# Forty one-expert tiles written out, all experts read ahead, gathers six tiles ahead

## What was changed

TensorE, ScalarE and VectorE run the forty tiles as straight code, with constants for addresses of tiles and for semaphores. TensorE reads all forty experts into registers: 16 before the table's products, 24 behind them. For that VectorE computes `owner` right behind the tiles' ends, ahead of the one-hot products and no longer behind them. GpSimd gathers 6 tiles ahead.

```diff
@@ -58,7 +58,8 @@
 
 NS = 2 * B * N // P + E
 RING = 8
-AHEAD = 10
+OWNERS = 8
+AHEAD = 6
 NTAB = 2 * P + E + 16 + P + NS + TILES + NS
 
 
@@ -761,15 +762,14 @@
             act.wait_ge(ld_k, 16 * 4)
             act.sem_inc(g_ok, 4)
             act.wait_ge(own_done, 1)
-            with act.Fori(0, NS // RING) as it:
-                for j in range(RING):
-                    e = act.value_load(owner[0:1, bass.ds(it * RING + j, 1)], min_val=0, max_val=E - 1)
-                    act.wait_ge(up_ps, it * RING + (j + 5))
-                    act.wait_ge(dn_ps, it * RING + (j + 1))
-                    for pt in range(PT):
-                        last = nc.scalar.activation(G[j % 4][:, pt, :], ps[:, j % 4, P * pt:P * (pt + 1)], ACT.Gelu_apprx_tanh,
-                                                    bias=b1s[:, bass.ds(e, 1), pt])
-                    last.then_inc(g_ok, 1)
+            for s in range(NS):
+                e = act.value_load(owner[0:1, s:s + 1], min_val=0, max_val=E - 1)
+                act.wait_ge(up_ps, s + 5)
+                act.wait_ge(dn_ps, s + 1)
+                for pt in range(PT):
+                    last = nc.scalar.activation(G[s % 4][:, pt, :], ps[:, s % 4, P * pt:P * (pt + 1)], ACT.Gelu_apprx_tanh,
+                                                bias=b1s[:, bass.ds(e, 1), pt])
+                last.then_inc(g_ok, 1)
             act.wait_ge(w_ready, 1)
             for c in range(CH):
                 act.wait_ge(ld_pair[c], 16)
@@ -1048,6 +1048,10 @@
                                          tab[:, None, T_THR:T_THR + 16].to_broadcast([P, E, 16]), ALU.is_gt))
             link(nc.vector.tensor_reduce(out=n_tiles, in_=above, axis=AX.X, op=ALU.add))
             link(nc.vector.tensor_tensor_scan(t_ends, n_tiles, n_tiles, 0.0, ALU.add, ALU.bypass))
+            link(nc.vector.tensor_tensor(past, tab[:, T_SLOT:T_SLOT + NS, None].to_broadcast([P, NS, E]),
+                                         t_ends[:, None, :].to_broadcast([P, NS, E]), ALU.is_ge))
+            link(nc.vector.tensor_reduce(out=owner_f, in_=past, axis=AX.X, op=ALU.add))
+            nc.vector.tensor_scalar(owner, owner_f, float(E - 1), None, ALU.min).then_inc(own_done, 1)
             link(nc.vector.tensor_tensor(t_starts, t_ends, n_tiles, ALU.subtract))
             link(nc.vector.scalar_tensor_tensor(out=slot_of, in0=t_starts[:, None, :].to_broadcast([P, TILES, E]), scalar=float(P),
                                                 in1=ps[:, 0, 0:P].rearrange("p (t e) -> p t e", e=E), op0=ALU.mult, op1=ALU.add))
@@ -1065,10 +1069,6 @@
                                              tab[:, None, T_COL:T_COL + P].to_broadcast([P, TILES, P]), ALU.is_equal))
                 nc.vector.tensor_tensor(hot_tile[:, a, :, 0, :], hot_tile[:, a, :, 1, :],
                                         tab[:, T_TOK:T_TOK + TILES, None].to_broadcast([P, TILES, NS]), ALU.mult).then_inc(hot_done, 1)
-            link(nc.vector.tensor_tensor(past, tab[:, T_SLOT:T_SLOT + NS, None].to_broadcast([P, NS, E]),
-                                         t_ends[:, None, :].to_broadcast([P, NS, E]), ALU.is_ge))
-            link(nc.vector.tensor_reduce(out=owner_f, in_=past, axis=AX.X, op=ALU.add))
-            nc.vector.tensor_scalar(owner, owner_f, float(E - 1), None, ALU.min).then_inc(own_done, 1)
             v.wait_ge(table_ps, 1)
             link(nc.vector.tensor_copy(at_slot.rearrange("p a b s -> p (a b s)"), ps[:, 7, 0:4 * NS]))
             nc.vector.tensor_tensor(tok_f, at_slot[:, 0, 0], at_slot[:, 1, 0], ALU.add)
@@ -1106,17 +1106,12 @@
                 columns(s, s)
             gelu_low(0, 0)
 
-            def step_experts(it, last):
-                for j in range(RING):
-                    if not (last and j >= RING - 3):
-                        columns(j + 3, it * RING + (j + 3))
-                    if not (last and j >= RING - 1):
-                        gelu_low(j + 1, it * RING + (j + 1))
-                    expert_rows(j, it * RING + j)
-
-            with v.Fori(0, NS // RING - 1) as it:
-                step_experts(it, False)
-            step_experts(NS // RING - 1, True)
+            for s in range(NS):
+                if s + 3 < NS:
+                    columns(s + 3, s + 3)
+                if s + 1 < NS:
+                    gelu_low(s + 1, s + 1)
+                expert_rows(s, s)
 
             v.wait_ge(w_ready, 2)
             for c in range(CH):
@@ -1339,33 +1334,36 @@
             pe.wait_ge(cnt_done, 1)
             mm(ps[:, 0, 0:P], cnt16, tab16[:, T_PRE:T_PRE + P], start=False, stop=True)
             mm(ps[:, 0, P:P + E], cnt16, tab16[:, T_SEL:T_SEL + E], start=True, stop=True).then_inc(rank_ps, 1)
+            def experts_of(s, n):
+
+                return list(nc.values_load_multi_w_load_instructions(owner[0:1, s:s + n], engines=(mybir.EngineType.PE,),
+                                                                     min_val=0, max_val=E - 1)[1])
+
+            pe.wait_ge(own_done, 1)
+            owner_of = experts_of(0, OWNERS) + experts_of(OWNERS, OWNERS)
             for a in range(2):
                 pe.wait_ge(hot_done, a + 1)
                 for t in range(TILES):
                     last = mm(ps[:, 7, 2 * NS * a:2 * NS * (a + 1)], hot_row[:, a, t, :],
                               hot_tile[:, a, t].rearrange("p b s -> p (b s)"), start=t == 0, stop=t == TILES - 1)
             last.then_inc(table_ps, 1)
+            for s in range(2 * OWNERS, NS, OWNERS):
+                owner_of += experts_of(s, OWNERS)
 
             pe.wait_ge(ff_split, 4)
             pe.wait_ge(b2_split, 5)
-            pe.wait_ge(own_done, 1)
             pe.sem_inc(dn_ps, 4)
             pe.sem_inc(up_ps, 4)
             w1hf, w1lf = (w[:].rearrange("p e f -> p (e f)") for w in (w1h, w1l))
             w2hf, w2lf = (w[:].rearrange("p e a d -> p (e a d)") for w in (w2h, w2l))
 
-            def experts_of(s, n):
-
-                return list(nc.values_load_multi_w_load_instructions(owner[0:1, bass.ds(s, n)], engines=(mybir.EngineType.PE,),
-                                                                     min_val=0, max_val=E - 1)[1])
-
-            def turn(j, it, s):
-
-                pe.wait_ge(got_sem[j % RING], it * 16 + (16 * (j // RING) + 16))
+            def turn(j, s):
+
+                pe.wait_ge(got_sem[s % RING], 16 * (s // RING) + 16)
                 pe.wait_ge(xt_done, s + 1)
                 for a in range(2):
                     last = nc.tensor.transpose(ps[:, 4 + j % 2, :].bitcast(F16)[:, P * a:P * (a + 1)],
-                                               got[:, bass.ds(s, 1), P * a:P * (a + 1)].rearrange("p a d -> p (a d)"), id16)
+                                               got[:, s, P * a:P * (a + 1)], id16)
                 last.then_inc(xt_ps, 1)
 
             def up(j, s, e):
@@ -1391,23 +1389,16 @@
                     last = mm(bank, Glo[j % 4][:, pt, :], w2hf[:, at], start=False, stop=pt == PT - 1)
                 last.then_inc(dn_ps, 1)
 
-            def step_of_experts(it, last):
-                e = experts_of(it * RING, RING if last else RING + 2)
-                for j in range(RING):
-                    if not (last and j >= RING - 3):
-                        turn(j + 3, it, it * RING + (j + 3))
-                    if not (last and j >= RING - 2):
-                        up(j + 2, it * RING + (j + 2), e[j + 2])
-                    down(j, it * RING + j, e[j])
-
-            e = experts_of(0, 2)
             for s in range(3):
-                turn(s, 0, s)
+                turn(s, s)
                 if s:
-                    up(s - 1, s - 1, e[s - 1])
-            with pe.Fori(0, NS // RING - 1) as it:
-                step_of_experts(it, False)
-            step_of_experts(NS // RING - 1, True)
+                    up(s - 1, s - 1, owner_of[s - 1])
+            for s in range(NS):
+                if s + 3 < NS:
+                    turn(s + 3, s + 3)
+                if s + 2 < NS:
+                    up(s + 2, s + 2, owner_of[s + 2])
+                down(s, s, owner_of[s])
 
 
 def kernel(L0_attn_x, L0_attn_Wq, L0_attn_Wk, L0_attn_Wv, L0_attn_Wk_enc, L0_attn_Wv_enc, L0_attn_Wout,
```

## The computation

```python
# B=2 sequences of n=1024 tokens, D=128; H=16 heads, FD=16, HD=64; E=8 experts, K=2 chosen, P=512
def attention(h):                       # quadratic Taylor feature map, causal, plus 64 encoder keys
    A = tril(q_f @ k_f.T); out = (A @ v + (q_f @ k_enc_f.T) @ v_enc) / z
    return out @ Wout.T

def ffn(x):
    xf = x.reshape(B * S, D)
    scores = xf @ Wr + br
    _, top_idx = jax.lax.top_k(scores, K)
    mask = one_hot(top_idx, E).sum(-2) > 0
    router_weights = softmax(where(mask, scores, -inf))
    h = gelu(einsum('td,edp->etp', xf, W1) + b1[:, None, :])
    y = einsum('etp,epd->etd', h, W2) + b2[:, None, :]
    return einsum('te,etd->td', router_weights, y)

h = layernorm(x) * (1 + ca) + sa;  x = x + ga * attention(h)
h = layernorm(x) * (1 + cb) + sb;  return x + gb * ffn(h)
```

## Where the time went without the edit

| | us |
|---|---|
| median of 3 runs (lowest, highest) | 679.94 (679.46, 680.88) |
| the profiled execution | 680.02 |
| its span | 678.3 |
| busy: PE, DVE, POOL, ACT | 444.8, 450.9, 389.7, 325.8 |
| the three owner operations on DVE (from 518.70 us) | 0.48, 0.48, 0.18 |
| the table's last products on PE, begin and duration | 518.84, 1.25 |
| first gather, begin | 522.76 |
| first transposes of a gathered tile, begin | 525.43 |
| first transposes inside the loop of turns, begin | 533.74 |
| a gather or scatter alone on POOL, with the gap behind it | 1.0 and 0.3 |

### One profiled run, no edit

One profiled execution on the slowest core, in us unless ns is written; L12 is line 12 of the kernel. 1 busy time (PEld: TensorE's weight loads), 2 busy tenths in 40 slices (PEclk: granted clock), 3 DMA queues, 4 the chain that ended last, 5 costly groups with the idle time before them and its releaser, 6 DMA issues.

```text
span 678.3 us, 18967 instructions
## 1 busy us (share of the span) xinstructions
PE 444.8 (66%) x6780; PEld 326.7 (48%) x6781; DVE 450.9 (66%) x663; ACT 325.8 (48%) x483; POOL 389.7 (57%) x348
## 2 busy tenths in 40 slices
PE   4358002976888788878888885676331778797770
PEld 3123001324666566656656664666321556566650
DVE  6985001338999699979999999777777233243335
ACT  3456002657667567757776663464340333342333
POOL 0597301007999499949996996565201775575440
PEclk9579555989999799989998999898755698797895
DMA  8306835899322222222222210000020110111105
GB/s 298 156 3 162 183 132 154 183 180 200 91 70 68 70 68 69 68 70 69 68 69 68 80 58 2 1 0 1 1 63 4 50 50 31 35 51 32 30 34 185
DMA packets 50545, 54.40 MB, mean 80 GB/s; under 512 B 14258, under 2 KB 40242, under 8 KB 50100
## 3 DMA queue, kind: packets, MB, share of 16 engines
q1 hardware_dynamic: 43572, 44.04, 23.8%
q0 software_dynamic: 6912, 9.46, 5.6%
HBM read 30.78 MB, written 22.68 MB: 79 GB/s over the span
## 4 chain that ended last, share of the span: by engine, by line
PE 39%; DVE 22%; issue 13%; SPq 11%; DMA 7%; ACT 6%; POOL 1%; DVEq 1%; ACTq 0%; POOLq 0%
DVE arena L917 9%; PE ps L1220 6%; SPq L413 6%; PE ps L1232 5%; PE ps L1233 4%; PE ps L1234 4%; ACT arena L736 4%; PE ps L1140 4%; DVE arena L956 3%; SPq L445 3%; PE ps L1390 2%; DMA scratch_v<-vst 2%; PE ps L1142 2%; PE ps L1141 2%; PE ps L1367 2%
## 5 line engine op out<-in xcount | busy, mean ns | idle before, releaser
L917 DVE TENSOR_TENSOR arena<-arena 128x1024 f16<-128x1024 f32 x112 | 194.4, 1770 | 14.8 <-ACT arena L736 9.6
L736 ACT ACTIVATE arena<-ps,sqb 128x1024 f32<-128x1024 f32 x128 | 138.5, 1114 | 73.7 <-PE ps L1220 35.9
L1232 PE MATMUL ps<-arena 128*128 128x65 f16 x1152 | 123.1, 195 | 36.6 <-DVE arena L917 34.7
L1232 PEld LDWEIGHTS ps<-arena 128*128 128x128 bf16 x1152 | 108.5, 98 | 70.4 <-DVE arena L917 60.2
L1233 PE MATMUL ps<-arena 128*128 128x64 f16 x1152 | 122.8, 197 | 0.0
L1234 PE MATMUL ps<-arena 128*128 128x65 f16 x1152 | 122.3, 194 | 0.0
L568 POOL TENSOR_SCALAR_AFFINE_SELECT arena<-arena 128x256 f32<-128x256 f32 (+2 forms) x112 | 99.6, 917 | 18.2 <-ACT arena L736 17.8
L1233 PEld LDWEIGHTS ps<-arena 128*128 128x128 bf16 x1152 | 109.1, 99 | 1.4 <-issue 1.1
L1234 PEld LDWEIGHTS ps<-arena 128*128 128x128 f16 x1152 | 109.2, 101 | 0.0
L1220 PE MATMUL ps<-arena 128*128 128x512 f16 (+3 forms) x416 | 97.4, 335 | 10.5 <-issue 7.1
L770 ACT ACTIVATE arena<-ps,b1s 128x128 f32<-128x128 f32 x160 | 45.6, 368 | 100.2 <-PE ps L1142 98.6
(11 more groups left out here) (231 smaller groups left out, 1264.3 us busy)
## 6 DMA issues: line engine op xcount, KB each, us to landing
arena<-scratch_v SPq DMA_DIRECT2D x16, 520.0 KB, 3.4
scratch_v<-vst SPq DMA_DIRECT2D x8, 520.0 KB, 8.5
arena<-scratch_q SPq DMA_DIRECT2D x16, 256.0 KB, 2.9
arena<-scratch_k SPq DMA_DIRECT2D x32, 128.0 KB, 2.9
scratch_v<-arena SPq DMA_DIRECT2D x4, 520.0 KB, 8.4
scratch_v<-hTf SPq DMA_DIRECT2D x4, 520.0 KB, 9.3
arena<-w_dram SPq DMA_DIRECT2D x1, 2048.0 KB, 13.7
C<-w_dram SPq DMA_DIRECT2D x1, 2048.0 KB, 17.9
```

The lines of the kernel that those rows point to most:

```text
L736: nc.scalar.activation(A32[k % A_BUFS], Sb[k % S_BUFS], ACT.Square, bias=sqb[:, 0:1], scale=SQ_SCALE).then_inc(sq_done, 1)
L917: nc.vector.tensor_tensor(Alo[k % A_BUFS], a, hi, ALU.subtract).then_inc(lo_done, 1)
L1232: mm(y, hi[:, off:off + P], vv[:, 0:HD + 1], start=first and n == 0, stop=True, skip_group_check=True)
```

## Timing with the edit

New time over old: 0.9715, so faster.

The changed kernel took 662.0 us (median of four runs, 659.1 to 663.1) against 680.41 us; the ratio is 0.9715, with a 95% interval of 0.9671 to 0.9758. The profiled execution took 659.1 us, with a span of 657.4 us.

A forecast was written before the change was run, and what follows sets the result against it. Expert tiles were taken as bound by TensorE before, by GpSimd after. The last scatter moves from 657.84 to about 633.6 us, tail unchanged: 24 us less, 1 us taken off for stalls, giving 657 us, range 651 to 665.

The forecast's parts named there:

- GpSimd as the new limit: Expert tiles after the change: one scatter and one gather on GpSimd take 2.65 us, more than TensorE's 2.42 us a tile.
- Six gathers ahead are enough: GpSimd's gathers for the expert tiles: six ahead suffice, since a gather is issued about three tiles before its use.
- The terms of the sum: Last scatter near 633.6 us: first scatter near 538.3, 33 pairs in 87.5 us, six scatters in 7.8 us.
- first full step: TensorE's start on the expert tiles, with the second to fourth rows landed: still near 534 us.
- The first wait: TensorE before the first tiles: not saved, as 24 reads behind the table's products take some 9 us, ending near 530.5 us.
- the moved operations: Owner operations moved earlier on VectorE: add about 1.2 us to its chain, hidden by TensorE's reads of experts.
- The written-out form: TensorE's expert tiles: all take the last turn's 2.42 us instead of the loop's 2.73 us.
- The way to a slower kernel: TensorE's written-out 40 tiles not fetched in time: stalls of about 0.8 us a tile, 31 us, 687 us; slower: chance 0.04.

## Looking back

### Why the prediction was right, and where its steps missed

**Main cause.** The kernel became faster because TensorE, which limited the forty expert tiles, no longer stops to read experts and to work out addresses; it then runs into GpSimd's queue, which keeps part of the gain. From the first gather to the last scatter the kernel before took 135.08 us and the changed one 113.69 us. With the straight code, but thirty of the forty reads put back at the heads of the turns, it was 119.72 us: the straight code is 15.4 us of the 21.4, the thirty reads 6.0. How much the reads are worth hangs on GpSimd's queue: with ten gathers ahead in both kernels the same thirty reads made 10.0 us (119.27 and 109.31 us).

**Where the straight code's part comes from.** The kernel before, with nothing changed but a constant address in the transposes of a tile, had a stretch of 127.86 us: 7.2 us are the address. (That kernel transposes the rows of the first eight tiles in every turn, with all its waits in place.) TensorE's idle time at the reads was 20.8 us before and 15.9 us in the straight code with thirty reads at the heads, 4.9 us less. If the two simply add, 3.3 us of the 15.4 remain, and what they are was not measured apart.

**GpSimd as the new limit: right.** It was forecast from one gather and one scatter, 2.65 us, against 2.42 us of TensorE. With four of 27 products of each tile left out, the pace of a pair (one gather and one scatter) stayed at 2.73 us, the stretch shortened by 1.3 us, and TensorE's waits for gathers rose from 7.0 to 18.7 us. GpSimd's engine time is 1.01 to 1.03 us for most of these DMAs, with 0.3 us between two. The Trainium skill, GPSIMD Engine Reference, "When to use GPSIMD", says that a DMA issued through GpSimd has its descriptors generated by a pair of that engine's cores. The trace agrees in that each of the 80 DMAs holds the engine, for 0.98 to 1.50 us.

**"Six gathers ahead are enough": this step failed.** With ten ahead and nothing else changed the stretch was 109.31 us, 4.4 us shorter (655.13 us, ratio to the kernel before 0.9641). With six ahead TensorE waited 7.0 us for gathers in 11 places, but the cost lies in GpSimd's idle time at the two ends. At the start GpSimd had issued its six gathers and stood idle for 3.43 us before the first scatter, where with ten ahead it issued further gathers. At the end it idled for 4.1 us in three waits: the last gather was issued at 624.41 us, its rows could be used at 628.30 us, and the last three tiles had to follow before the last scatter, at 636.89 us. The step compared the mean pace of a gather with its use three tiles later; it left out the start, and that the last gather stands behind nearly all scatters in GpSimd's queue, so that TensorE's last tiles come behind GpSimd's work and not beside it. In the kernel before the number made no difference (135.10 us with six): there TensorE was the limit.

**The terms of the sum.** The last scatter was forecast at 633.6 us and began at 636.89. The first scatter came 2.7 us earlier than forecast (535.64, not 538.3 us), as 24 reads took 8.0 us and not 9, and TensorE was ready at 528.55 us and began its first full step at 532.15 us, not near 534. The pairs took 2.73 us and not 2.65, 2.6 us more over 33 of them; eight DMAs of 1.15 to 1.50 us, instead of the usual 1.02, make 2.7 us among them, which is all of it (what these eight have in common is told at the end). The last six scatters took 636.89 - 625.73 = 11.2 us and not 7.8, 3.4 us more, since they waited for TensorE behind the last gather. The errors partly cancel: 633.6 - 2.7 + 2.6 + 3.4 = 636.9. That the sum came so near is in part luck. So 657 us stood against 659.1 us in the profiled run and a median of 662.0 us, inside the range of 651 to 665.

**The first wait: nearly right; the moved operations: not hidden.** The first wait was to stay as it was. The reads ahead cost TensorE 2.73 us behind the landing of the first gather, and still its first full step (from the fourth tile's transposes on) began 8.95 us behind the first gather's issue, against 10.98 us before. VectorE's earlier computation of the owners was to cost nothing, hidden by these reads. It lengthened the way to the first gather by 1.1 us (14.76 us before, 15.90 us after, from VectorE's first count of the tiles). The 24 reads hide none of it, as they stand behind the table's last products, and those came 1.1 us later too (10.84 us before, 11.97 us after, from the same point). The stretch begins at the first gather and so does not hold this cost.

**The written-out form: right, and now explained.** Tiles of 2.42 us instead of 2.73 were read from the last turn of the kernel before. With reads ahead and ten gathers ahead, five tiles in the straight code took 12.2 us together (551.76 to 563.93 us), 2.43 us each.

**The way to a slower kernel did not happen.** Stalls of some 0.8 us a tile for code not fetched in time would show in those tiles; none does. No run shows the 0.8 us.

### What to carry to other kernels

When waits are taken off the limiting engine, add up the queue of the next one from end to end, its fixed gaps included, and look at what its last operation releases: here 80 indirect DMAs at 1.38 us were a floor of 109 us that cut a further saving. How deep a prefetch must be is set by that new limit, and a depth that made no difference in the old kernel (135.08 and 135.10 us) can cost 4.4 us in the new one. Values read into registers by a sequencer cost time on the path (here 0.33 us each for 24 behind the table, 0.53 us each for thirty at the heads of the turns), and so does an address worked out in a register ahead of a pair of short products (7.2 us over the 32 tiles of the loop, some 0.22 us a tile).

### What the runs showed of the hardware that was not expected

Nine of GpSimd's DMAs took 1.14 to 1.50 us instead of 1.02. Just ahead of each of them VectorE had begun an operation with two inputs, the subtraction that splits gelu's result. Some of them in the timelines of the changed kernel, first VectorE's, then GpSimd's:

```profile
551.78 0.68 DVE L1095 TENSOR_TENSOR arena<-arena 128x512 f16<-128x512 f32 x1
...
568.40 0.68 DVE L1095 TENSOR_TENSOR arena<-arena 128x512 f16<-128x512 f32 x1
...
593.00 0.68 DVE L1095 TENSOR_TENSOR arena<-arena 128x512 f16<-128x512 f32 x1
...
628.83 0.68 DVE L1095 TENSOR_TENSOR arena<-arena 128x512 f16<-128x512 f32 x1
```

```profile
568.52 1.45 POOL L631 DMA_INDIRECT scratch_y<-C,arena  x1 [0.30 <-issue]
...
593.06 1.50 POOL L631 DMA_INDIRECT scratch_y<-C,arena  x1 [0.30 <-DVE C L1101]
...
629.25 1.14 POOL L631 DMA_INDIRECT scratch_y<-C,arena  x1 [1.19 <-DVE C L1101]
```

The scatters at 551.91 (1.45 us, shown in the section on the result), 568.52 and 593.06 us began 0.06 to 0.13 us behind the start of VectorE's subtraction, and took 0.43 to 0.48 us longer than the others; the one at 629.25 us began 0.42 us behind it and took only 0.12 us longer. The later such a DMA begins, the shorter it is, so that all nine end 1.56 to 1.58 us behind the start of the subtraction. The eight traces together have 59 DMAs that began 0.03 to 0.49 us behind the start of a subtraction: each of them took 1.08 us or more and ended 1.54 to 1.59 us behind it. Of the other 581 none took over 1.04 us, but for the first gather of each trace (1.16 us). In the kernel before only three DMAs fell into that place, for 1.08 to 1.14 us; with ten gathers ahead in the changed kernel it was 14, and they make 5.1 of the 109.31 us. The Trainium skill, GPSIMD Engine Reference, "Key points", says that GpSimd shares its SBUF interfaces with VectorE and contends with its instructions of two SBUF inputs. These DMAs agree. Their times tie the longer duration to the subtraction; but no run here moved or left out the subtraction, so the cause, and that it lies at these interfaces, is argued and not shown.

A lower clock did not come with more work of TensorE: with four of 27 products left out and 18.7 us of waits for gathers, the granted clock was 0.83 between 560 and 570 us (PE busy for 7.87 us), where the changed kernel had 1.00 (8.98 us). Idle time alone does not tell it either: between 570 and 580 us the same kernel had 1.00 with PE busy for 7.38 us.
